# Layer prologues of a four-layer graph transformer: a second tile for x, ones written later, gate after the queries, second group's projection among the maxima

**Profiler page.** One profiled execution on the slowest core, in us unless ns is written; L12 is line 12 of the kernel. 1 busy time (PEld: TensorE's weight loads), 2 busy tenths in 40 slices (PEclk: granted clock), 3 DMA queues, 4 the chain that ended last, 5 costly groups with the idle time before them and its releaser, 6 DMA issues. The chain is left out here.

```text
span 5844.3 us, 78415 instructions
## 1 busy us (share of the span) xinstructions
PE 5207.4 (89%) x25344; PEld 2663.5 (46%) x25344; DVE 3805.6 (65%) x5502; ACT 2481.2 (42%) x2944; POOL 2620.7 (45%) x1363
## 2 busy tenths in 40 slices
PE   6999999999999988999999999788789999999997
PEld 3454544545354443444444444377634444444443
DVE  5756565756656526677766767377677767776774
ACT  2535444353535432444444444455424444344434
POOL 1425343342524333555665656300025555556556
PEclk7999999999999997999999999899879999899988
DMA  4223132222223103323232332233223232313230
GB/s 122 72 74 84 49 89 68 66 81 61 82 74 85 40 29 84 80 63 98 68 99 62 88 89 69 83 109 119 83 80 92 55 92 66 97 55 91 66 91 28
DMA packets 333026, 450.51 MB, mean 77 GB/s; under 512 B 62322, under 2 KB 226546, under 8 KB 332618
## 3 DMA queue, kind: packets, MB, share of 16 engines
q1 hardware_dynamic: 332618, 445.17, 27.3%
HBM read 222.89 MB, written 68.52 MB: 50 GB/s over the span
## 5 line engine op out<-in xcount | busy, mean ns | idle before, releaser
L1344 POOL TENSOR_TENSOR L_probs<-L_probs,L_edge_t 128x1024 f32<-128x1024 f32 x768 | 1876.0, 2443 | 2131.7 <-ACT L_probs L919 2124.8
L1096 DVE TENSOR_REDUCE L_max_part<-L_small 128x1 f32<-128x512 f32 x2880 | 1879.9, 685 | 979.0 <-PE L_small L623 946.3
L623 PE MATMUL L_small<-L_k_stack,L_q_stack 96*128 96x512 f32 (+1 forms) x2880 | 1393.6, 524 | 131.9 <-DVE L_max_part L1096 87.0
L919 ACT ACTIVATE L_probs<-L_big 128x1024 f32<-128x1024 f32 x768 | 786.3, 1024 | 1462.6 <-PE L_big L654 1461.9
L1141 DVE TENSOR_TENSOR L_probs<-L_big,L_edge_t 128x1024 f32<-128x1024 f32 x768 | 937.5, 1221 | 397.2 <-ACT L_big L919 390.5
L654 PE MATMUL L_big<-L_q_stack,L_k_stack 98*128 98x512 f32 (+1 forms) x3072 | 995.1, 437 | 122.4 <-DVE L_probs L1141 64.4
L623 PEld LDWEIGHTS L_small<-L_k_stack,L_q_stack 96*128 96x128 f32 (+1 forms) x2880 | 541.2, 197 | 943.7 <-DVE L_max_part L1096 504.7
L670 PE MATMUL L_pv<-L_probs,L_v 128*32 128x512 f32 x6144 | 900.5, 661 | 0.3
L676 PE MATMUL L_rowsum<-L_probs,ones 128*32 128x512 f32 x6144 | 858.7, 633 | 0.0
L919 ACT ACTIVATE L_big<-L_big 128x1024 f32<-128x1024 f32 x768 | 782.4, 1019 | 32.2 <-PE L_big L654 31.4
L654 PEld LDWEIGHTS L_big<-L_q_stack,L_k_stack 98*128 98x128 f32 (+1 forms) x3072 | 586.1, 203 | 431.5 <-DVE L_probs L1141 156.9
(11 more groups left out here) (128 smaller groups left out, 4534.4 us busy)
## 6 DMA issues: line engine op xcount, KB each, us to landing
L_edge_t<-adj_turned SPq DMA_DIRECT2D x256, 256.0 KB, 5.2
L_q_stack<-L_split_hi SPq DMA_DIRECT2D x384, 128.0 KB, 2.3
L_k_stack<-L_split_hi SPq DMA_DIRECT2D x384, 128.0 KB, 2.4
L_adj<-in_adj SPq DMA_DIRECT2D x128, 256.0 KB, 3.0
adj_turned<-L_edge_t SPq DMA_DIRECT2D x128, 256.0 KB, 2.1
L_adj<-in_adj SPq DMA_DIRECT2D x64, 512.0 KB, 3.6
L_q_stack<-L_split_lo SPq DMA_DIRECT2D x192, 128.0 KB, 2.4
L_k_stack<-L_split_lo SPq DMA_DIRECT2D x192, 128.0 KB, 2.4
```

The costliest lines, as they stand in the source:

```text
L623: pe.matmul(tile[:, :], qs[g][0:k_max, h, c * P:(c + 1) * P], ks[g][0:k_max, h, mh * HALF:(mh + 1) * HALF], start=True, stop=True).then_in ...
L919: act.activation(out, tile[:, :], ACT.Exp).then_inc(exp_done, 1)
L1096: dve.tensor_reduce(max_part[:, h * NC + c, mh:mh + 1], tile[:, :], AX.X, ALU.max).then_inc(max_taken, 1)
L1344: pool.tensor_tensor(pr, pr, et[:, mc, None, nh * HALF:(nh + 1) * HALF].to_broadcast([P, 2, HALF]), ALU.mult).then_inc(probs_ready[0], 1)
```

**Starting point.**

| what | value |
|---|---|
| runs, us | 5836.92, 5849.52, 5845.45; median 5845.45 |
| profiled execution, its own time / span, us | 5846.11 / 5844.3 |
| PE / DVE / ACT / POOL busy, share of the span | 89% / 65% / 42% / 45% |
| mean granted TensorE clock of the core | 0.913 of full |
| granted clock, first slice of 40 | 0.7 of full |
| L0: first DVE statistics of x; second half of x issued | 10.93; 21.11 |
| L0: first softmax scores of the pipeline | 120.23 |
| L1: first load of x issued; first transposes of x; of its second half | 2178.47; 2187.31; 2193.93 |
| L3: first load of x issued; raw weights turned from; second half of x turned from | 4203.10; 4213.40; 4224.64 |

**Computes.**

```python
def attention(x, adj):                        # L0; L1 and L3 differ in the terms named below
    h = layernorm(x) * g1 + b1                # L0 alone; L1 and L3 project x itself
    q, k, v = h @ Wq + bq, h @ Wk + bk, h @ Wv + bv      # L3: Wq.T and so on
    logits = q @ k.T / sqrt(32) + bias        # L0: 2*adj-1; L1: a_i + c_j + b_g + log(adj), a and c = x @ w_g; L3: log(adj)
    w = softmax(logits)                       # L0: then weighted by 0.25 + 0.75*adj and normalised again
    return w @ v                              # then output projection, residual, LayerNorm, feed-forward (by layer)
```

**Change tried.** In the prologues of L0, L1 and L3 the second half of the first graph's x goes to a tile of its own (y[1], free at that time) and is issued right behind the weights of Q and K. The loads are counted on separate semaphores, so that Q and K wait for their own weights and V for its own. PE no longer waits for the constants. The ones of group 1's stacks are written later, behind the work for group 0, and the stacks of group 1 wait for them. In L1 the gate projection ("ca") moves behind Q and K, and its wait in the DMA queue from the first stack to the bias rows. Q and K of group 1 are projected between the tenth and the eleventh pair of maxima. Cut to the core:

```diff
 def prologue_jobs(turns_adj):
     for v in range(MAX_UNITS // 2):
+        if v == 10:
+            jobs.append(("qk", 1))
...
-        n_consts = 4 + (1 if is_l1 else 3) + is_l0
+        n_weights, n_v, n_late = WEIGHT_LOADS[name]
+        n_consts = 2 + (1 if is_l1 else 3) + is_l0
+        def x_tile(b, hf):
+            return y[1] if hf == 1 and isinstance(b, int) and b == 0 else xbuf
+        def wait_x(eng, b, hf):
+            if hf == 1 and isinstance(b, int) and b == 0:
+                eng.wait_ge(x_late_loaded, DMA)
+            elif isinstance(b, int) and b == 0:
+                eng.wait_ge(x_loaded, DMA)
+            else:
+                eng.wait_ge(x_loaded, (b * 2 + hf) * DMA)
...
 # SP (DMA queue)
             def stack_biases(b, g):
                 if is_l1:
+                    sp.wait_ge(ca_ready, (b + 1) * 2)
             def stack(b, g, h):
                 if h == 0:
                     sp.wait_ge(split_ready, splits)
-                    if is_l1:
-                        sp.wait_ge(ca_ready, ca_halves)
             load_x(0, 0)
-            for t, n in ((wq, "Wq"), (wk, "Wk"), (wv, "Wv")) if not is_l3 else ():
+            for t, n in ((wq, "Wq"), (wk, "Wk")) if not is_l3 else ():
+            sp.dma_start(x_tile(0, 1)[:, :, :], rows_of(x_in, 0, 1)).then_inc(x_late_loaded, DMA)
             (bq, bk; then g1, b1 of L0, or the raw weights of L3)
+            if is_l1: wg, bg on v_loaded
+            if not is_l3: wv on v_loaded
+            load(bv_bc[:, :], ..., v_loaded)
             if is_l0:
                 load_adj(0, 0, 0)
                 load_adj(0, 0, 1)
-            load_x(0, 1)
...
             def graph(b, first, last):
+                if first:
+                    sp.wait_ge(q_ones_ready, 1)
+                    sp.wait_ge(k_ones_ready, 1)
                 if here:
                     stack(b, 1, 0)
...
 # PE
-            pe.wait_ge(consts_ready, n_consts)
             (turn_weights for L3; turn_x(0, hf, k))
             pe.wait_ge(weights_loaded, n_weights * DMA)
+            project_qk(0, 0, 0)
+            project_qk(0, 0, 1)
+            pe.wait_ge(v_loaded, n_v * DMA)
             if is_l1:
                 project_ca(0, 0)
                 project_ca(0, 1)
-            project_qk(0, 0, 0)
-            project_qk(0, 0, 1)
             project_v(0, 0)
             project_v(0, 1)
-            project_qk(0, 1, 0)
-            project_qk(0, 1, 1)
             for what, i in prologue_jobs(is_l0):
                 if what == "et":
                     turn_adj(0, 0, i)
+                elif what == "qk":
+                    project_qk(0, 1, 0)
+                    project_qk(0, 1, 1)
                 else:
                     score_two_for_max(i)
 # ACT: copy_qk(0, 1, 0) and copy_qk(0, 1, 1) move to the same place among the jobs
 # DVE
-            for g in range(G):
-                dve.memset(ks[g][3 * HD:P, :, :].bitcast(F32), 1.0).then_inc(consts_ready, 1)
             (small constants)
+            dve.memset(ks[0][3 * HD:P, :, :].bitcast(F32), 1.0).then_inc(consts_ready, 1)
-            dve.wait_ge(consts_ready, n_consts)
             (copies of the turned weights in L3)
-            dve.wait_ge(weights_loaded, n_weights * DMA)
+            if is_l0:
+                for hf in range(2):
+                    x_stats(0, hf)
+                dve.wait_ge(weights_loaded, n_weights * DMA)
             for hf in range(2):
-                if is_l0:
-                    x_stats(0, hf)
                 for k in range(KC):
                     x_to_t(0, hf, k)
+            split(0, 0, 0)
+            split(0, 0, 1)
             if is_l1:
+                dve.wait_ge(v_loaded, n_v * DMA)
                 take_ca(0, 0)
                 take_ca(0, 1)
-            split(0, 0, 0)
-            split(0, 0, 1)
+            dve.memset(ks[1][3 * HD:P, :, :].bitcast(F32), 1.0).then_inc(k_ones_ready, 1)
 # POOL
-            for g in range(G):
-                pool.memset(qs[g][3 * HD:P, :, :].bitcast(F32), 1.0).then_inc(consts_ready, 1)
+            pool.memset(qs[0][3 * HD:P, :, :].bitcast(F32), 1.0).then_inc(consts_ready, 1)
             pool.wait_ge(consts_ready, n_consts)
-            pool.wait_ge(weights_loaded, n_weights * DMA)
             if is_l0:
                 for hf in range(2):
                     x_rstd(0, hf)
+                pool.wait_ge(xln_shift, 2)
+            pool.memset(qs[1][3 * HD:P, :, :].bitcast(F32), 1.0).then_inc(q_ones_ready, 1)
+            pool.wait_ge(q_ones_ready, 1)
+            pool.wait_ge(v_loaded, n_v * DMA)
             bias_v(0, 0)
```

More of the change, by code:

```diff
@@ L39 @@
 CLOSE_STEPS = (7, 9)
-WEIGHT_LOADS = {"L0": (8, 8), "L1": (9, 0), "L3": (3, 3)}
+WEIGHT_LOADS = {"L0": (6, 2, 8), "L1": (4, 5, 0), "L3": (2, 1, 3)}
 def prologue_jobs(turns_adj):
@@ L154, in attention_layer @@
         late_loaded = sem("late_loaded")
+        v_loaded, x_late_loaded = sem("v_loaded"), sem("x_late_loaded")
+        q_ones_ready, k_ones_ready = sem("q_ones_ready"), sem("k_ones_ready")
         weights_loaded, w_raw_loaded, w_turned = sem("weights_loaded"), sem("w_raw_loaded"), sem("w_turned")
@@ L253, in second_jobs @@
             return maxima[2:n] + others + maxima[n:]
-        n_weights, n_late = WEIGHT_LOADS[name]
-        n_consts = 4 + (1 if is_l1 else 3) + is_l0
+        n_weights, n_v, n_late = WEIGHT_LOADS[name]
[9 more added lines that the diff above has]
+                eng.wait_ge(x_loaded, (b * 2 + hf) * DMA)
         block = ctx.enter_context(nc.Block())
@@ L264, in _ @@
         def _(sp):
-            n_loads = {weights_loaded: 0, late_loaded: 0}
+            n_loads = {weights_loaded: 0, v_loaded: 0, late_loaded: 0}
             def load(dst, src, signal=weights_loaded):
@@ L312, in stack @@
                 if h == 0:
-                    splits, ca_halves, scores_before = (b * G + g) * 2 + 2, (b + 1) * 2, step_no(b - 1, g, STEPS) * 2
+                    splits, scores_before = (b * G + g) * 2 + 2, step_no(b - 1, g, STEPS) * 2
                     sp.wait_ge(split_ready, splits)
-                    if is_l1:
-                        sp.wait_ge(ca_ready, ca_halves)
                     wait_from(sp, scored, scores_before)
@@ L385, in _ @@
                                  w[n].rearrange("(k p) i -> p k i", p=P)).then_inc(w_raw_loaded, DMA)
+            if is_l1:
+                load(wg[:, :, 0:1], w["w_g"][D:2 * D].rearrange("(k p o) -> p k o", p=P, o=1), v_loaded)
+                load(wg[:, :, 1:2], w["w_g"][0:D].rearrange("(k p o) -> p k o", p=P, o=1), v_loaded)
+                sp.wait_ge(bg_cleared, 1)
+                load(bg[0:1, :], w["b_g"], v_loaded)
+            if not is_l3:
+                load(wv[:, :, :], w["Wv"].rearrange("(k p) o -> p k o", p=P), v_loaded)
+            load(bv_bc[:, :], w["bv"][None, :].to_broadcast([P, D]), v_loaded)
             if is_l0:
@@ L402, in _ @@
                 load(beta_bc[:, :], w["beta"][None, :].to_broadcast([P, D]), late_loaded)
-            assert (n_loads[weights_loaded], n_loads[late_loaded]) == (n_weights, n_late)
+            assert tuple(n_loads.values()) == (n_weights, n_v, n_late)
             sp.wait_ge(consts_ready, n_consts)
@@ L571, in turn_x @@
                 else:
-                    pe.wait_ge(x_loaded, (b * 2 + hf + 1) * DMA)
+                    wait_x(pe, b, hf)
                 tile = small_slot(xt_ready, b * 4 + hf * 2 + k + 1)
                 for c in range(HC):
-                    mm = pe.transpose(tile[:, c * P:(c + 1) * P], xbuf[:, c, k * P:(k + 1) * P], ident[:, :])
+                    mm = pe.transpose(tile[:, c * P:(c + 1) * P], x_tile(b, hf)[:, c, k * P:(k + 1) * P], ident[:, :])
                 mm.then_inc(x_turned, 1)
@@ L796, in _ @@
                 project_ca(0, 1)
-            project_qk(0, 0, 0)
-            project_qk(0, 0, 1)
             project_v(0, 0)
             project_v(0, 1)
-            project_qk(0, 1, 0)
-            project_qk(0, 1, 1)
-            assert n_big % 2 == 0
             for what, i in prologue_jobs(is_l0):
@@ L806, in _ @@
                     turn_adj(0, 0, i)
+                elif what == "qk":
+                    assert n_big % 2 == 0
+                    project_qk(0, 1, 0)
+                    project_qk(0, 1, 1)
                 else:
@@ L886, in x_norm @@
             def x_norm(b, hf):
-                layernorm_apply(xbuf, xbuf, xln, xln_shift, xln_done, b * 2 + hf)
+                layernorm_apply(x_tile(b, hf), x_tile(b, hf), xln, xln_shift, xln_done, b * 2 + hf)
             def y_norm(b, j):
@@ L1005, in _ @@
             copy_v(0, 1)
-            copy_qk(0, 1, 0)
-            copy_qk(0, 1, 1)
             for what, i in prologue_jobs(is_l0):
@@ L1011, in _ @@
                     exp_edge(0, 0, i)
+                elif what == "qk":
+                    copy_qk(0, 1, 0)
+                    copy_qk(0, 1, 1)
             skip_small(1)
@@ L1066, in x_stats @@
             def x_stats(b, hf):
```

(18 more changed lines are left out.)

**Effect.** Run time went down by 0.72%.

The changed kernel took 5799.52 us (median of 4 runs, 5798.23 to 5801.86) against 5841.18 us for the kernel before on the same chip (4 runs, 5835.37 to 5849.52): a ratio of 0.9928, 95% interval 0.9914 to 0.9942, or 41.7 us less. The profiled execution took 5798.48 us, with a span of 5796.7 and a mean granted clock of 0.918 (0.913 before); PE, DVE, ACT and POOL were busy 90%, 66%, 43% and 45% of it. The first softmax scores of L0 began at 102.17.

The account below looks back on a forecast made before the run. Prologues were taken as serial latency, a chain of load, turn, project, split and stack with PE mostly waiting. Gains of 19 (L0), 16 (L1) and 7.5 (L3) made 43, or 34 at half pace; 39 taken: 5806 us, range 5789 to 5822.

Parts of the forecast that it names:

- Q of L0 starts 14 us earlier: L0 prologue: with x's second half loaded early and one memset fewer, Q starts at about 19.5 instead of 33.84.
- follows Q by 19.5 us instead of 33: L0 prologue: the first maxima need only the first head's stack, not all stacks, which saves 13.5 us more.
- The projection of group 1, inserted among the maxima, costs 8.4 us a layer: Among the maxima: 2 x 3.60 us at full pace plus a refill of 1.2, which VectorE waits out.
- L1: transposes end 9 us earlier, then 22.5 us to the first pair: L1 prologue: 22.5 instead of 38 us, set by the gate's bias rows; less 8.4, a net gain of 16 us.
- L3 nets 7.5 us: L3 prologue: Q gains only 3.5 us behind the raw weights; Q to first pair falls from 32 to 19.5.
- The sum is 43, discounted to 39 for the clock: All three prologues: 43 us gained, or 34 if the inserted Q at half pace gives back 3 per layer; 39 taken.
- The way to slower: All three layers: inserted projection wholly at half pace (14.6 us), stacks no sooner; some 15 us lost, 5860 us, chance 0.02.

**Why the prediction was right.**

The main cause of the 41.7 us: in three layers, run one after another, the prologue (from the layer's first load of x to the last of its 32 pairs of maxima) is a serial chain, and the change brought its end forward by 18.1, 15.7 and 12.9 us in the traces of L0, L1 and L3, 46.7 in all. Two thirds of this came from an earlier start of Q and K of the first group: with all of the change but the moved projection the kernel took 5811.4 us (ratio to the kernel before 0.9955) and its prologues were 31.2 us shorter. One third came from the moved projection: with that alone the kernel took 5827.2 us (ratio 0.9974) and the prologues were 16.9 us shorter. What lies outside the prologues was 0.9 us shorter, so nothing there carries the gain.

Step by step:

- *Q of L0 starts 14 us earlier, since the second half of x no longer waits for its tile and one memset goes.* Measured 13.0. With one tile for both halves again Q was 8.8 us later, with all ones written at the start 4.3, with both undone 13.2: the whole of it. The missing microsecond lies on POOL by the trace: it has one set of scale and shift tiles, and began its second half at 14.01, when ScalarE had normalised the first, 1.6 us after VectorE's statistics for it had ended. No run gave it a second set.
- *The first pair of maxima (score matmuls whose row maxima VectorE takes) follows Q by 19.5 us instead of 33, as it needs only the first head's stack.* Measured 18.9 in L0. With the projection put back ahead of the maxima it was 32.3 again. The pair began 1.8 us after the issue of that head's last DMA had ended.
- *The projection of group 1, inserted among the maxima, costs 8.4 us a layer.* The maxima's stage got 8.9, 8.8 and 8.0 us longer: 25.7 in all against 25.2; with the projection put back ahead it had its old length within 0.4 us. The inserted Q did run mostly at half pace, 5.8 to 6.4 us instead of 3.60, and VectorE idled 8.8, 9.4 and 8.5 us, and 1.2 to 1.5 more one pair later. That is above the 8.4. By the trace what came back lies in the first pairs, which no longer wait for ScalarE's copies, and in pairs that ran at full pace (0.73 us instead of 1.22); no run priced these two.
- *L1: transposes end 9 us earlier, then 22.5 us to the first pair.* Measured 7.7 (18.26 to 10.57 after the layer's start) and 21.1. The second half of x, issued behind the weights of Q and K, was in use 6.2 us after its issue; the first half took 3.9. The pair was expected to wait for the bias rows of the gate; the trace names no releaser, but it began 2.2 us after the last of their DMAs was issued, as in L0 2.4 us after the last stack DMA.
- *L3 nets 7.5 us.* This was the mis-sized term: it measured 12.9. The raw weights were expected later, behind more data; they came 0.9 us earlier (9.4 instead of 10.3 us after the layer's start), and Q began 5.5 us earlier instead of 3.5. The data ahead did cost something, since without the second half of x among it the weights were there after 7.8 us; what else brought them forward stays open. And Q to the first pair took 16.5 us instead of 19.5. That 19.5 was L0's figure, worked out with a Q of 6.68 us; here Q took 3.67, as the granted clock was 1.00, 2.4 GHz, from its first matmul, after PE had turned weights and both halves of x almost without a break (busy 7.74 of 9.50 us). With one tile for both halves, and so a break, it took 5.54 us again.
- *The sum is 43, discounted to 39 for the clock.* The traces gave 46.7, the runs 41.7. The discount had no basis in what happened: the inserted Q did run mostly at half pace, but the price came out at 8.6 a layer, close to the 8.4 without that loss. That 39 lies so near to 41.7 is in part luck: in the traces L3 gave 5 us more than forecast, L0 1 us less, and the profiled execution before was itself 4.9 us above its median.
- *The way to slower: the inserted projection wholly at half pace and the stacks arriving no sooner than the maxima had begun before, some 15 us lost.* That sum does not add up as it stands: three times its 14.6 us are 44. Of its two conditions the first came true in part, for Q and not for K (3.60 us); of the second nothing showed. In L0 the first head's stack began to be issued at 34.2 us instead of 47.5, and its six DMAs took 3.8 us as before.

**What to carry to other kernels.**

Where layers run one after the other, a microsecond off a prologue is a microsecond off the whole time (46.7 of the 47.6 us by which the two traces differ here), however small its share of the busy time; read it off the timeline and ask of each start what released it. A tile that is used twice and a constant written too early can be one delay: the second tile for x and the later writing of the ones, undone singly, cost 11.6 and 2.1 us here, together 22.0, so an experiment that undoes one part understates a chain. Work that is off the chain in one place may be put where an engine waits, but its price there is what the next engine waits out (8 to 9 us for 7.2 us of matmuls at full pace), to be set against the wait that it removes (13 to 15 us a layer here, from the runs that moved it alone or put it back).

**What the runs showed of the hardware.**

In L3's prologue the granted clock was 1.00 (2.4 GHz) through Q, K and V, fell to 0.50 (1.2 GHz) after PE had idled for 2.50 us and then been busy 1.95 of 3.10 us in the first maxima, and stayed at 0.50 with PE busy 7.67 of the next 8.40 us. It came back to 1.00 in the course of each inserted projection. Eight matmuls of 512 columns took 3.60 us at 1.00, and 5.75 to 6.38 us in the inserted Q, where the mean was 0.56 to 0.62. The clock's record does not show this everywhere: L0's first Q took 6.40 us in a stretch whose granted clock reads 1.00, so durations have to be read beside it. With such differences a delay put ahead of Q was not passed on in full: with the ones of both groups at the start L0's Q began 4.3 us later and its maxima ended 2.2 us later. Single times would not have told the parts apart: the kernel before ran from 5824.6 to 5864.3 us over 21 runs on one chip, more than any one part is worth, so stages of the trace and medians were compared.
